# One tile of 48 fetched row by row from SyncE, by byte addresses in registers, in loops of three rounds

## The diff under test

SP fetches one tile of 48 instead of one of 64: in the rounds in the middle, the last tile of every sixth group (32 tiles, before 24). VectorE works out the byte addresses (row number times 1024, limited to the table) of these tiles once, SP turns each tile's column of 128 into a row of SBUF, and the loaded registers are used as offsets into `h_table` seen as bytes, without the copy and the range that the helper `numbers` gave them. Behind each 32 rows SP starts the edge transfer of one group; before, all eight edge transfers of a round stood ahead of its 128 rows. The loops of SP and PE now cover three rounds (24 groups, four tiles of SP).

```diff
@@ sizes @@
+SP_EACH = 6
+ROW = 4 * D
...
-    MID = (NG - RAWS - 1) // RG
+    LOOP = 3 * RG
+    LOOPS = (NG - RAWS - 1) // LOOP
+    MID = LOOPS * 3
...
+    SP_TILES = MID * RG // SP_EACH
+    def by_sp(h):
+        return h % SP_EACH == SP_EACH - 1
+    SP_AT = {h % RG: h for h in range(LOOP) if by_sp(h)}
@@ SP @@
-            for i in range(1, MID + 1):
-                sp.dma_start(row_src[:, i, :], src[0:1, :, i * RT + RT - 1 + EG * G], allow_slow_non_contiguous=True).then_inc(row_src_in, 16)
-            sp.wait_ge(row_src_in, 16 * MID)
+            sp.wait_ge(src_bytes_ready, 1)
+            for n in range(SP_TILES):
+                sp.dma_start(rows_flat[:, n * P:(n + 1) * P], src_bytes[:, n:n + 1],
+                             allow_slow_non_contiguous=True).then_inc(row_src_in, 16)
+            sp.wait_ge(row_src_in, 16 * SP_TILES)
             row_regs = registers(nc.sync, BY_ROW)
-
-            def load_rows(i):
+            h_bytes = h_table.rearrange("r d -> (r d)").bitcast(U8)
+
+            def load_rows(n, slot, landed, between):
                 for c in range(P // BY_ROW):
-                    at = numbers(nc.sync, row_regs, rows_flat, i * P + c * BY_ROW, NB * P - 1)
+                    nc.sync.load(row_regs, rows_flat[0:1, bass.ds(n * P + c * BY_ROW, BY_ROW)])
                     for q in range(BY_ROW):
+                        at = bass.RuntimeValue.of_register_unchecked(row_regs[q], min_val=0, max_val=(NB * P - 1) * ROW)
                         lane_at = c * BY_ROW + q
-                        sp.dma_start(ring[lane_at:lane_at + 1, RT - 1, 0:D], h_table[bass.ds(at[q], 1), :]
-                                     ).then_inc(rows_in[c], 16)
-
-            with nc.Fori(1, MID + 1, engines=[mybir.EngineType.SP], hint_back_edge=True) as i:
-                for k in range(RG):
-                    load_edges(k, i * RG + k + EG, i * RG + k + EG + 1)
-                load_rows(i)
+                        sp.dma_start(ring[lane_at:lane_at + 1, slot, 0:D].bitcast(U8),
+                                     h_bytes[bass.ds(at, ROW)].rearrange("(a n) -> a n", a=1)
+                                     ).then_inc(landed, 16)
+                    between(c)
+
+            def middle_edges(o, h):
+                load_edges(h % RG, o * LOOP + RAWS + h, o * LOOP + RG + h + EG + 1)
+
+            for h in range(SP_EACH):
+                middle_edges(0, h)
+            with nc.Fori(0, LOOPS, engines=[mybir.EngineType.SP], hint_back_edge=True) as o:
+                for n in range(len(SP_AT)):
+                    h = n * SP_EACH + SP_EACH - 1
+                    load_rows(o * len(SP_AT) + n, h % RG * G + G - 1, rows_in[n % 2], lambda c: middle_edges(o, h + 1 + c))
+                    for ahead in range(P // BY_ROW, SP_EACH):
+                        middle_edges(o, h + 1 + ahead)
@@ GpSimd @@
-                by_row = k == RG - 1 and g < NG - TAIL
+                by_row = by_sp(g - RAWS) and g < NG - TAIL
                 gather(g, k, h_table, landed(k), ENDS if g == NG - 1 else G - 1 if by_row else G)
@@ PE @@
-                    if slot == RT - 1 and fetched == "SP":
-                        for c in range(P // BY_ROW):
-                            pe.wait_ge(rows_in[c], uses * (16 * BY_ROW))
+                    if j == G - 1 and fetched == "middle" and by_sp(k):
+                        n = k // SP_EACH
+                        pe.wait_ge(rows_in[n % 2], (i * (len(SP_AT) // 2) + n // 2 + 1) * (16 * P))
...
-            with nc.Fori(1, MID + 1, engines=[mybir.EngineType.PE], hint_back_edge=True) as i:
-                for k in range(RG):
-                    group(0, i, k, "SP")
+            with nc.Fori(0, LOOPS, engines=[mybir.EngineType.PE], hint_back_edge=True) as o:
+                for h in range(LOOP):
+                    group(0, o, h, "middle")
@@ VectorE, after the first phase @@
+            def byte_addresses():
+                dve.wait_ge(src_in, 16)
+                nc.vector.tensor_scalar(src_bytes[:, :], src_all[:, RAWS + SP_EACH - 1:RAWS + MID * RG:SP_EACH, G - 1],
+                                        (ROW - 1).bit_length(), None, ALU.logical_shift_left).then_inc(src_shifted, 1)
+                dve.wait_ge(src_shifted, 1)
+                nc.vector.tensor_scalar(src_bytes[:, :], src_bytes[:, :], 0, (NB * P - 1) * ROW, ALU.max, ALU.min).then_inc(src_bytes_ready, 1)
```

More of the change, by code:

```diff
@@ L9 @@
 I32 = mybir.dt.int32
+U8 = mybir.dt.uint8
 ALU = mybir.AluOpType
@@ L120, in build @@
         blk = sb("blk", [P, T + 1])
-        xs = sb("xs", [P, XS, XB, D])
+        xs_flat = sb("xs", [P, XS * XB * D + D])
+        xs = xs_flat[:, 0:XS * XB * D].rearrange("p (s b d) -> p s b d", b=XB, d=D)
         h_end, x_end, hb_end = xs[:, 2, 0:LAG, :], xs[:, 3, 0:LAG, :], xs[:, 4, 0:LAG, :]
-        xs_flat = xs[:, :, :, :].rearrange("p s b d -> p (s b d)")
         extra = xs_flat[:, 0:max(EG, 1) * G * F].rearrange("p (t f) -> p t f", f=F)
-        rows_flat = xs_flat[0:1, 3 * XB * D:3 * XB * D + ROUNDS * P].bitcast(I32)
+        rows_flat = xs_flat[0:1, EG * G * F:EG * G * F + SP_TILES * P].bitcast(I32)
+        src_bytes = sb("src_bytes", [P, SP_TILES], I32)
         def staged(n):
@@ L136, in raw_tile @@
             return ring[:, n * G + j, :] if n < RG else extra[:, (n - RG) * G + j, :]
-        row_src = rows_flat.rearrange("a (i p) -> a i p", p=P)
         flat = onehot[:, :, :].rearrange("p j f -> p (j f)")
@@ L267, in build @@
         row_src_in = sem("row_src_in")
-        rows_in = [sem(f"rows_in{c}") for c in range(P // BY_ROW)]
+        src_shifted = sem("src_shifted")
+        src_bytes_ready = sem("src_bytes_ready")
+        rows_in = [sem(f"rows_in{c}") for c in range(2)]
         gathered = [sem(f"gathered{q}") for q in range(RG * PAIRS)]
@@ L409, in _ @@
             sp.dma_start(h_end, h_blocks[:, NB - LAG:NB, :]).then_inc(end_rows_in, 16)
             sp.dma_start(x_end, x_blocks[:, NB - LAG:NB, :]).then_inc(end_rows_in, 16)
-            for k in range(TAIL):
-                g = NG - TAIL + k
-                load_edges(k, g, g + 1)
             sp.wait_ge(tables, 1)
@@ L584, in group @@
             def group(p, i, k, fetched, tiles=G):
-                offset = {"raw": 0, "extra": RG, "SP": EG, "tail": EG, "later": 0}[fetched]
-                g = i * RG + k + offset
+                offset = {"raw": 0, "extra": RG, "middle": RAWS, "tail": RAWS + MID * RG, "later": 0}[fetched]
+                g = i * (LOOP if fetched == "middle" else RG) + k + offset
                 steered = numbers(nc.tensor, regs, steer_flat, g * W, *[1] * G, G - 1, 1, T)
@@ L591, in group @@
                 rhs = extra if fetched == "extra" else ring
-                uses = i if fetched in ("SP", "tail") else (p - 1) * ROUNDS + i + 1 + MID + (1 if k < TAIL else 0)
+                slot = k % RG
+                if fetched == "middle":
+                    uses = i * 3 + k // RG + 1
+                elif fetched == "tail":
+                    uses = MID + 1
+                else:
+                    uses = (p - 1) * ROUNDS + i + 1 + MID + (1 if k < TAIL else 0)
                 if fetched == "extra":
@@ L598, in group @@
                 else:
-                    pe.wait_ge(edges_in[k], (uses + 1) * 16)
+                    pe.wait_ge(edges_in[slot], (uses + 1) * 16)
                 pe.wait_ge(onehots, p * NG + g + 1)
@@ L604, in rows_of @@
                 def rows_of(j):
-                    slot = k * G + j
-                    pair = slot // PT
                     if fetched in ("raw", "extra"):
                         return
-                    if slot == RT - 1 and fetched == "SP":
-                        for c in range(P // BY_ROW):
-                            pe.wait_ge(rows_in[c], uses * (16 * BY_ROW))
[L613 to L617, removed]
+                    pair = slot * PAIRS + j // PT
+                    last = j // PT == PAIRS - 1
+                    if j == G - 1 and fetched == "middle" and by_sp(k):
+                        n = k // SP_EACH
+                        pe.wait_ge(rows_in[n % 2], (i * (len(SP_AT) // 2) + n // 2 + 1) * (16 * P))
+                    if j % PT:
                         return
                     short = 0
-                    if k == TAIL - 1 and fetched != "SP":
+                    if slot == TAIL - 1 and fetched != "middle":
                         short += PT - min(max(ENDS - j, 0), PT)
-                    if pair == RG * PAIRS - 1:
-                        short += MID
-                    pe.wait_ge(gathered[pair], uses * (16 * PT) - short * 16)
+                    if last and slot in SP_AT and fetched == "middle":
+                        first = (k // RG + 1) * PT - (1 if k >= SP_AT[slot] else 0)
+                        pe.wait_ge(gathered[pair], i * (16 * (3 * PT - 1)) + first * 16)
+                    else:
+                        if last and slot in SP_AT:
+                            short += LOOPS
```

(14 more changed lines are left out.)

## The computation

```python
h = jnp.maximum(_layernorm(x, axis=-1), 0.0)
# _L0_gnn_ref(nodes=h, edges, senders=src, receivers=dst):
sender_features = nodes[senders]
msg_in = jnp.concatenate([sender_features, edges], axis=-1)
messages = msg_in @ W_message
agg = jax.ops.segment_sum(messages, receivers, num_segments=total_nodes)
h = _layer_norm(jax.nn.relu(agg) + nodes, ln_aggr_scale, ln_aggr_bias)
nodes_out = _relu_mlp_skip(h, [mlp_W0, mlp_W1, mlp_W2], [mlp_b0, mlp_b1, mlp_b2])
nodes_new = _layer_norm(nodes + nodes_out, ln_out_scale, ln_out_bias)
# the kernel returns x + nodes_new
```

## The kernel as it stood

| | |
|---|---|
| time, median of 3 runs | 2129.61 us (2123.9 to 2131.54) |
| profiled execution | 2132.59 us, its span 2130.8 us |
| busy PE / VectorE / ScalarE / GpSimd | 76% / 45% / 19% / 74% |
| chain that ended last | POOL 33%, SPq 30%, issue 21%, PE 8% |
| POOL line 436, waiting for PE | 13.0 us in 8 times, the longest 10.9 us, between 100 and 400 us |
| PE, waiting for SP's rows before its matmuls | 98.6 us at line 629, 83.7 us at line 499, nearly all of it before 1200 us |
| SP, waiting for a free slot (line 343) | 89.1 us in 19 times |
| mean granted TensorE clock | 0.906 |

### Profiler output for the unedited kernel

How to read it: one execution, slowest core, us unless ns; L and a number is a source line. 1 busy time by engine, 2 the same in 40 slices (tenths; PEclk the granted TensorE clock), 3 DMA queues, 4 the chain that set the end, 5 groups by cost and what they waited for, 6 DMA issues and landing times.

```text
span 2130.8 us, 41823 instructions
## 1 busy us (share of the span) xinstructions
PE 1621.8 (76%) x6722; PEld 1119.5 (53%) x6723; DVE 967.3 (45%) x4162; ACT 409.4 (19%) x1209; POOL 1580.4 (74%) x1645
## 2 busy tenths in 40 slices
PE   0169797688769669768877888887888887877886
PEld 0047565466547547545655555554555555545554
DVE  7965453354335335334434343434433434433445
ACT  6851111111112112111111111111111111111112
POOL 7757777777777777777777777777777777777772
PEclk9989897898889889889989999999988999999988
DMA  9986556646646655664665565566566466466461
GB/s 384 319 213 174 155 154 166 165 142 167 169 132 176 170 149 153 171 166 136 174 165 143 157 174 158 143 168 161 147 165 162 139 167 171 138 165 162 141 187 56
DMA packets 369326, 357.18 MB, mean 168 GB/s; under 512 B 256288, under 2 KB 312672, under 8 KB 369152
## 3 DMA queue, kind: packets, MB, share of 16 engines
q0 software_dynamic: 78576, 214.67, 35.8%
q1 hardware_dynamic: 233984, 89.44, 17.1%
q10 hardware_dynamic: 56592, 51.54, 7.7%
HBM read 329.01 MB, written 26.48 MB: 167 GB/s over the span
## 4 chain that ended last, share of the span: by engine, by line
POOL 33%; SPq 30%; issue 21%; PE 8%; DVE 3%; DMA 2%; ACT 2%; DVEq 0%; POOLq 0%; ACTq 0%
POOL ring L436 33%; SPq L402 21%; SPq L328 5%; SPq L343 3%; PE acc_banks L629 3%; PE agg_bank L505 1%; SPq L329 1%; DVE x_stats L1049 1%; PE agg_bank L510 1%; DMA ring<-x 1%; ACT xs L762 1%; PE y_bank L493 1%; ACT ring L762 1%; PE z_bank L493 1%; DMA ring<-h_table,src_all 1%
## 5 line engine op out<-in xcount | busy, mean ns | idle before, releaser
L436 POOL DMA_INDIRECT ring<-h_table,src_all x1557 | 1497.9, 962 | 490.4 <-issue 472.1
L629 PE MATMUL acc_banks<-ring,onehot 128*128 128x320 f32 x3290 | 1042.5, 467 | 321.3 <-DMA ring<-h_table,src_all 178.8
L629 PEld LDWEIGHTS acc_banks<-ring,onehot 128*128 128x128 f32 x3290 | 636.1, 202 | 686.4 <-issue 495.0
L1170 DVE TENSOR_SCALAR onehot<-iota,dst_rel 128x128 f32<-128x128 f32 x1664 | 349.2, 295 | 351.1 <-PE acc_banks L629 323.4
L831 DVE TENSOR_TENSOR visit_rows<-agg_bank,visit_rows 128x256 f32<-128x256 f32 x98 | 41.6, 424 | 733.7 <-PE agg_bank L510 728.9
L679 ACT ACTIVATE uT<-z_bank,fp 128x128 f32<-128x128 f32 x196 | 79.1, 453 | 1276.8 <-PE z_bank L499 1276.8
L505 PE MATMUL agg_bank<-wm,ST 128*128 128x256 f32 (+1 forms) x582 | 172.7, 420 | 0.0
L505 PEld LDWEIGHTS agg_bank<-wm,ST 128*128 128x128 f32 (+1 forms) x582 | 110.9, 203 | 60.3 <-issue 40.4
L685 ACT ACTIVATE r_bank<-y_bank,fp 128x128 f32<-128x128 f32 x196 | 58.7, 338 | 296.6 <-PE y_bank L493 296.6
L510 PE MATMUL agg_bank<-wl,u 128*128 128x256 f32 x392 | 113.5, 413 | 0.0
L493 PEld LDWEIGHTS y_bank<-u,wl 128*128 128x128 f32 x784 | 105.6, 196 | 5.7 <-issue 0.3
(11 more groups left out here) (173 smaller groups left out, 1131.2 us busy)
## 6 DMA issues: line engine op xcount, KB each, us to landing
ring<-edges SPq DMA_DIRECT2D x206, 256.0 KB, 5.9
ring<-h_table SPq DMA_DIRECT2D x3072, 1.0 KB
ring<-h_table,src_all POOLq DMA_INDIRECT x1557
h_in<-h_table ACTq DMA_DIRECT2D x98, 128.0 KB
visit_rows<-h_table ACTq DMA_DIRECT2D x98, 128.0 KB
visit_rows<-x ACTq DMA_DIRECT2D x98, 128.0 KB
out<-o ACTq DMA_DIRECT2D x93, 128.0 KB
xs<-x SPq DMA_DIRECT2D x10, 896.0 KB, 13.9
```

The source lines that it names most:

```text
L436: nc.gpsimd.indirect_dma_start(out=ring[:, k * G + j, 0:D], out_offset=None, in_=rows, in_offset=bass.IndirectOffsetOnAxis(ap=src_all[:, g ...
L629: return nc.tensor.matmul(acc_of(at), onehot[:, hot + j, :], rhs[:, k * G + j, :], start=False, stop=True, skip_group_check=True)
L1170: op = nc.vector.tensor_scalar(onehot[:, ((k + AHEAD) % OG) * G + j, :], iota[:, :], dst_rel[:, bass.ds((g + AHEAD) * G + j, 1)], None, AL ...
```

## Forecast, written ahead of the run

The prediction took GpSimd's gathers to set the pace, provided SP keeps up. From 2129.6 us it took 10.1 for eight gathers and 10.9 for a wait, giving 2108.6: forecast 2109 us, between 2098 and 2150.

## Timing with the edit

The edit saved 0.53% of the run time.

The changed kernel takes 2114.62 us (2111.2 to 2118.07 in 8 runs), the kernel before on the same chip 2124.78 us (2121.35 to 2131.54 in 8 runs): a ratio of 0.9947 with a 95% interval of 0.9936 to 0.9959, that is 11 us less by the ratio, 10 by the medians. It is a small gain, just above half a per cent. The profiled execution of the changed kernel took 2114.83 us, its span 2113.2 us.

What follows compares the result with a forecast made beforehand.

Steps and rivals of the forecast that it cites:

- faster by over half a per cent: Whole kernel: the predicted outcome of a gain over 0.5%, chance 0.64; within 0.5% had 0.12, slower by over 0.5% 0.24.
- first term: GpSimd's gathers: SP takes 8 tiles from GpSimd, 8 x 1.265 = 10.1 us less.
- a limit of 0.342 us a row: SP's rows: 43.8 us left for 128 rows while GpSimd does 47 gathers in 59.5 us, 0.342 us a row.
- 0.27 us: SP's rows: both register instructions go, so a row falls from 0.42 to about 0.27 us, 50 us per six groups.
- one of them staying: SP's rows: if one of the two register instructions stays, about 0.34 us a row, just inside GpSimd's pace.
- way to the slower side: SP's rows: addresses still formed in registers, 0.38 us a row, SP 64.3 against 59.5 us, near 2240 us; slower 0.24.
- the second term of the sum: GpSimd's single wait for PE: 10.9 us should go if SP's rows come earlier in the first rounds.
- the base: Start of the sum: 2129.6 us for the kernel before, from which 10.1 and 10.9 us were taken.

## Looking back

### Why the prediction was right, and where its sum was not

The forecast was 2109 us, between 2098 and 2150, most likely faster by over half a per cent. The kernel took 2114.62 us, 0.9947 (0.9936 to 0.9959) of the time before.

**The main cause of the gain is that GpSimd issues eight gathers fewer (1549, not 1557), and it issues one every 1.25 us almost without a break from the start of the edge work to its end.** With the eight gathers given back and everything else of the change kept, the kernel took 2123.3 us; with sixteen given back it took 2132.9 us. So 8.7 and 18.3 us for 8 and 16 gathers, 1.1 us each, somewhat less than the 1.25 us from one start to the next in the trace. The forecast's first term, 8 x 1.265 = 10.1 us, had the right mechanism and was 1.4 us too large, which is not clear of noise: two sets of runs of the kernel before alone have medians of 2124.8 and 2127.1 us. TensorE's granted clock does not explain the times: it was 0.92 in the changed kernel and 0.88 in the one that differs by the edge transfers issued six together, both at about 2115 us, and it was highest, 0.94, in the kernel with 16 gathers given back, at 2132.9 us.

The Trainium skill, page "DMA: Bandwidth & Descriptors", section "SWDGE vs HWDGE vs iDMA", says that for transfers issued by GpSimd a core of it runs a program to compute the descriptors. By that, the time for which a gather holds GpSimd would be GpSimd's own work and would not depend on how busy the DMA engines are. The trace agrees: a gather of 128 rows holds GpSimd for 946 ns in the median in the changed kernel, at 161 GB/s over most of it, and for the same 946 ns with the old row code put back, at 136 GB/s.

**The condition of the gain is that a row costs SP little enough.** The forecast worked out a limit of 0.342 us a row for SP to stay beside GpSimd, and expected 0.27 us, since it took both register instructions of a row to go. Only one went. The FUSED_REGOPS that formed the product is gone, the MOVE of 29 ns per row is still there, and so are 0.07 of the 0.12 us of gaps between instructions: 0.33 us a row. The forecast had named this case, too: one of them staying gives 0.34, just inside. With that, SP's tile with its six groups of edges takes 55.7 us, not 50, against 58.9 us of GpSimd. That it is really the row that counts was measured: with the old row code put back into the changed kernel, a tile with its edges took 69.1 us and the kernel 2480.3 us, GpSimd waiting 306.6 us for PE and PE 765.5 us for SP's rows. That was the mechanism of the forecast's way to the slower side, at a larger size: it reckoned 32 tiles x 4.8 us of SP's lag, less some 45 us of lead that SP would have, near 2240 us. With the measured lag of 69.1 - 58.9 = 10.2 us the same sum gives 2114.6 + 326 - 45 = 2396 us, 84 us short. No run shows such a lead.

**The step that failed is the second term of the sum: that a wait of GpSimd for PE of 10.9 us would go, because SP's rows would come earlier.** It stayed, with 10.3 us. It ends at about 144 us, and SP's first row is issued at 194.8 us in the kernel before. It comes from the start of the edge work, where PE is held by the end of the normalisation. The table gave the wait only as lying between 100 and 400 us, and PE's waits for SP's rows lay in the first half of the kernel as well; the two were put together without looking at the time of either. Without this term the sum is 2129.6 - 10.1 = 2119.5 us. The rest of the way to 2114.6 is the base: with the runs made beside the changed kernel the kernel before had a median of 2124.8 us, not 2129.6 (3 runs), and 2124.8 - 10.1 = 2114.7. That this comes within 0.1 us is luck, since the parts that were measured are 8.7 us for the gathers and 1.5 to 3.8 us for SP's side of the change, depending on which set of runs of the kernel before is taken. It is also by a hair that the gain, 0.53% (0.41 to 0.64), lies on the side of "over half a per cent".

PE's waits for SP's rows were no part of the time either. They fell from 182.3 to 121.3 us in the changed kernel, to 7.8 us with 24 tiles by byte addresses, and rose to 395.1 us with the edge transfers issued six together, and GpSimd's waits for PE after 150 us were 3.3, 2.1 and 2.7 us in these three. PE runs up to eight groups behind GpSimd and catches up. For the same reason the chain that ended last, which gives SP 30% before and after the change, points at the wrong engine: with 24 tiles by byte addresses it gives SP 0% and the kernel is no faster for it than 0.15%, and with 32 tiles and the edge transfers together it gives SP 72% at the time of the changed kernel.

What stays open: those 0.15% (0.04 to 0.25), by which the kernel with 24 tiles and cheap rows is below the kernel before with the same number of gathers. The waits of GpSimd hardly show them. Of the 4.0 us between the two profiled executions 0.6 lie before the first gather of `h_table`, 1.4 between the first and the last, 0.6 of that in waits, and 2.0 behind it; 1.5 of these last come after the last store to `out` has been issued (3.0 us to the end, against 1.6). That is one execution of each, so it is not shown that it holds in the others. Which share of the 69.1 - 55.7 us per tile belongs to the products and which to the copies was not run apart; by the durations in the traces the copies are 4 x 0.7 us and the row products most of the rest.

### What to carry to other kernels

Where one engine issues work at a fixed pace without a break, count its instructions: each one moved elsewhere was worth nearly its pitch here, 1.1 of 1.25 us, and all else that was changed was worth 0.15% at most as long as the helper that took the work over kept up. For the helper, work out the period of one whole cycle, with register loads and everything else it issues, and compare it with the pacing engine's; 69 against 59 us cost 17%, 56 and 58.8 against 59 us cost nothing that could be measured. And before a wait is booked as a gain, look up at what time it ends and what its releaser was doing then, not only which engine's name stands beside it.

### What the runs showed of the hardware

- A register offset that needs no product saves SP more than its instruction's own duration: in the changed kernel with the old row code the FUSED_REGOPS took 37 ns and a row (13.1 - 0.23) / 31 = 0.41 us, without it 0.33 us, so about 80 ns.
- An edge transfer of 256 KB takes SP 0.40 us to issue when it stands alone behind 32 row transfers, and 7.74 / 6 = 1.3 us in the mean when six follow one another (0.37 to 2.26 us singly in those six). The time depends on what was issued before; what makes it longer, no run shows.
- SP's load of 32 registers from SBUF takes 2.04 us in the median (2.037 to 2.044 us) in all six kernels; the four loads are 15% of a tile's 55.7 us.
